# Two sparse expert layers of a perceiver block: logits in the norm stage, token tables by single-pass products, first-layer weights issued in two steps

## The edit

The logits are formed in the norm stage, tile by tile behind the transposes; the mean square of layer 0 is worked out from the moments of the norm instead of by products. Of the first layer's weights, half of `up` is issued in the norm stage, the rest and `down` in the routing stage, with separate semaphores for `up` and `down`. The matrices of the token table are written as fp32r, `in_row` is made in pairs of tiles, for all choices at once, instead of choice by choice, and the multiplication by the token's number goes from VectorE to ScalarE. A token's places come sorted from `max` instead of from a scan and a masked reduction. The arithmetic on the shares moves from ahead of the expert loop into it. A clearing stage is added ahead of the norm `e`. `planes` is False, so the results are still gathered at the end, and the code under `planes` is not built.

```diff
 def norm_stage(...):
+            if rows is not None:                      # vector
+                nc.vector.memset(rows.ranked[:, :, rows.n:rows.n + 8], PAD)
+                ...                                   # layer 0: rows.router = rw0 * rscale
...
+            if rows is not None:
+                dve.wait_ge(logits_done, 1)
+                if rows.layer == 0:
+                    dve.wait_ge(rows.rms_step, 4)
+                    nc.vector.scalar_tensor_tensor(out=rows.logit[:], in0=scored, scalar=1.0 / math.sqrt(D),
+                        in1=rows.rms[:].unsqueeze(2).broadcast_to([P, NT, rows.n]), op0=ALU.mult, op1=ALU.mult)
+                    ...                               # the same into rows.ranked[:, :, 0:rows.n]
+                else:
+                    nc.vector.tensor_tensor(rows.logit[:], scored,
+                                            small(k, "rb1").unsqueeze(1).broadcast_to([P, NT, rows.n]), ALU.add)
...
+            def logits(t):                            # tensor
+                if rows.layer == 0 and t == 0:
+                    pe.wait_ge(rows.scaled_in, 1)
+                pe.wait_ge(h_kept, t + 1)
+                rw = rows.router if rows.layer == 0 else small(k, "rw1").rearrange("p (c e) -> p c e", c=C)
+                for c in range(C):
+                    last = nc.tensor.matmul(turned[:, t, D:D + rows.n], k.h_t[:, c, t * P:(t + 1) * P], rw[:, c, :],
+                                            start=c == 0, stop=c == C - 1)
+                return last
             for t in range(NT):
                 ...
                 last.then_inc(tile_turned, 1)
+                if rows is not None and t:
+                    logits(t - 1)
+            if rows is not None:
+                logits(NT - 1).then_inc(logits_done, 1)

 class Sparse:
+        self.planes = False
+    def load_up(self, sp, parts):
+        for part in parts:
+            own = slice(part * self.n // LOADS, (part + 1) * self.n // LOADS)
+            sp.dma_start(self.up[:, own], self.src[f"up{self.layer}"][:, own]).then_inc(self.up_in, 16)
+
+    def load_down(self, sp):
         for part in range(LOADS):
             own = slice(part * self.n // LOADS, (part + 1) * self.n // LOADS)
-            sp.dma_start(self.up[:, own], self.src[f"up{self.layer}"][:, own]).then_inc(self.weights_in, 16)
-            sp.dma_start(self.down[:, own], self.src[f"down{self.layer}"][:, own]).then_inc(self.weights_in, 16)
+            sp.dma_start(self.down[:, own], self.src[f"down{self.layer}"][:, own]).then_inc(self.down_in, 16)

 def sparse_route(nc, k, m, shared=None):
-        in_row, in_block = sb("in_row", [P, top_n, NT, P]), sb("in_block", [P, top_n, NT, N])
+        W = N + N % 2
+        in_row, in_block = sb("in_row", [P, NT, top_n, P], F32R), sb("in_block", [P, NT, top_n, W])
+        numbered = sb("numbered", [P, NT, top_n, W], F32R)
+        if layer == 0:
+            @block.sync
+            def _(sp):
+                m.load_up(sp, range(LOADS // 2, LOADS))
+                m.load_down(sp)
...
+            act.wait_ge(in_block_done, 1)             # scalar
+            for t in range(NT):
+                last = nc.scalar.activation(numbered[:, t], in_block[:, t], ACT.Identity, scale=number[:, t:t + 1])
+                last.then_inc(numbered_done, 1)
...                                                   # tensor: the logits are taken out
-            pe.wait_ge(in_block_done, 2)
-            for i in range(top_n):
-                pe.wait_ge(in_row_done, i + 1)
-                for t in range(NT):
-                    last = nc.tensor.matmul(token_ps[:, 0:N], in_row[:, i, t, :], in_block[:, i, t, :],
-                                            start=i == 0 and t == 0, stop=i == top_n - 1 and t == NT - 1)
+            for t in range(NT):
+                pe.wait_ge(numbered_done, t + 1)
+                pe.wait_ge(in_row_done, t // 2 + 1)
+                for i in range(top_n):
+                    last = nc.tensor.matmul(token_ps[:, 0:W], in_row[:, t, i, :], numbered[:, t, i, :],
+                                            start=t == 0 and i == 0, stop=t == NT - 1 and i == top_n - 1)
...                                                   # vector: the places
-            nc.vector.tensor_tensor_scan(flat(count[:]), ...)
-            nc.vector.tensor_tensor(nth[:], count[:], m.chosen[:], ALU.mult)
-            nc.vector.tensor_tensor(m.is_kth[:], for_all(nth), ..., ALU.is_equal)
-            nc.vector.tensor_tensor(of_kth[:], m.is_kth[:], for_all(place), ALU.mult)
-            nc.vector.tensor_reduce(place_kth[:], of_kth[:], AX, ALU.add)
-            nc.vector.tensor_tensor(in_block[:], in_block[:], m.constant("number")..., ALU.mult)
+            nc.vector.tensor_tensor(m.placed[:], rank_kept[:], m.chosen[:], ALU.mult)
+            for t in range(NT):
+                nc.vector.max(m.largest[:, t, :], m.placed[:, t, :])
+            for half in range(PAIRS):                 # NT // 2
+                two = slice(2 * half, 2 * half + 2)
+                nc.vector.tensor_tensor(in_row[:, two]..., after..., row_kth[:, two]..., ALU.is_equal)

 def sparse_experts(nc, k, m, func, first=None, shared=None):
-            pe.wait_ge(m.weights_in, 16 * 2 * LOADS)
+            pe.wait_ge(m.up_in, 16 * LOADS)
...
+                if j == 2:
+                    pe.wait_ge(m.down_in, 16 * LOADS)
...                                                   # vector, in the loop over blocks j
+                if j == 4:
+                    weights_kept()                    # kept = prob * chosen and its sum
+                if j == 6:
+                    sums_kept()                       # reciprocal, kept / sum
+                if j == 8:
+                    kth_marked()                      # of_kth = placed == largest
+                if j == 10:
+                    shares()                          # of_kth * kept
+                if j == 12:
+                    shares_summed()

 def perceiver_program(...):
-                norm_stage(nc, k, "c", load=moe.load, rows=moe)
+                def load_part(sp):
+                    moe.load_const(sp)
+                    moe.load_up(sp, range(LOADS // 2))
+
+                norm_stage(nc, k, "c", load=load_part, rows=moe)
...
+        clear_stage(nc)
         moe = Sparse(nc, ctx, 1, src, ctx)
```

More of the change, by code:

```diff
@@ L62 @@
 NPAR = 2 * NS + 1
-E1, TOP1 = 32, 4
-TOP0, LOADS, UNITS_FIRST = 2, 4, 2
+E1, TOP1, TOP0 = 32, 4, 2
+LOADS, UNITS_FIRST, PAD = 4, 2, -1e30
 MOE, _at = {}, 0
-for _name, _n in (("ones", P), ("behind", P), ("upto", E1), ("iota", P), ("number", NT), ("order0", TOP0 * NT),
-                  ("order1", TOP1 * NT)):
+for _name, _n in (("ones", P), ("behind", P), ("upto", E1), ("iota", P), ("after", P), ("number", TOP0 * NT),
+                  ("spare", (T * TOP0 + E0 * (P - 1)) // P)):
     MOE[_name] = (_at, _n)
@@ L145, in norm_stage @@
         tile_turned = ctx.enter_context(nc.semaphore(f"tile_turned_{tag}"))
+        h_kept, logits_done = (ctx.enter_context(nc.semaphore(f"{n}_{tag}")) if rows else None
+                               for n in ("h_kept", "logits_done"))
+        scored = turned[:, :, D:D + rows.n] if rows else None
         block = ctx.enter_context(nc.Block())
@@ L174, in _ @@
                                         ALU.subtract, ALU.mult).then_inc(normed, 1)
+            if rows is not None:
+                dve.wait_ge(logits_done, 1)
+                if rows.layer == 0:
+                    dve.wait_ge(rows.rms_step, 4)
+                    nc.vector.scalar_tensor_tensor(
+                        out=rows.logit[:], in0=scored, scalar=1.0 / math.sqrt(D),
+                        in1=rows.rms[:].unsqueeze(2).broadcast_to([P, NT, rows.n]), op0=ALU.mult, op1=ALU.mult)
+                    nc.vector.scalar_tensor_tensor(
+                        out=rows.ranked[:, :, 0:rows.n], in0=scored, scalar=1.0 / math.sqrt(D),
+                        in1=rows.rms[:].unsqueeze(2).broadcast_to([P, NT, rows.n]), op0=ALU.mult, op1=ALU.mult)
+                else:
+                    nc.vector.tensor_tensor(rows.logit[:], scored,
+                                            small(k, "rb1").unsqueeze(1).broadcast_to([P, NT, rows.n]), ALU.add)
         @block.gpsimd
@@ L180, in _ @@
                                     ALU.pow).then_inc(rstd_done, 1)
+            if rows is not None and rows.layer == 0:
+                pool.wait_ge(rstd_done, 1)
+                nc.gpsimd.tensor_tensor(rows.mean_sq[:], moments[:, :, 1], rstd[:], ALU.mult).then_inc(rows.rms_step, 1)
+                pool.wait_ge(rows.rms_step, 1)
+                nc.gpsimd.tensor_tensor(rows.mean_sq[:], rows.mean_sq[:], rstd[:], ALU.mult).then_inc(rows.rms_step, 1)
+                pool.wait_ge(rows.rms_step, 2)
+                nc.gpsimd.tensor_scalar(rows.mean_sq[:], rows.mean_sq[:], 1e-6, None, ALU.add).then_inc(rows.rms_step, 1)
+                pool.wait_ge(rows.rms_step, 3)
```

(146 more changed lines are left out.)

162 lines of the change are left out of this document (74 added, 88 removed).

## The program it belongs to

```python
def _L0_ffn_ref(x, ...):                    # 8 experts, 2 chosen, hidden 512
    var = jnp.mean(jnp.square(x), axis=-1, keepdims=True)
    r_in = x * rsqrt(var + 1e-06) * rsqrt(d) * router_scale
    logits = jnp.dot(r_in, router_w)
    probs = softmax(logits); _, top_k_idx = lax.top_k(logits, 2)
    ...                                     # chosen probs over their sum, times per_expert_scale
    gate0, gate1 = x @ gating_w[:, 0], x @ gating_w[:, 1]
    return einsum(gelu(gate0) * gate1, linear_w, combine)

def _L1_ffn_ref(x, ...):                    # 32 experts, 4 chosen, hidden 128
    scores = softmax(x @ router_w.T + router_bias)
    topk_scores, topk_idx = lax.top_k(scores, 4)      # over their sum
    expert_out = (silu(x @ gate_w) * (x @ up_w)) @ down_w
    out = sum over the chosen of expert_out * topk_scores
    return out + (silu(x @ sgate_w.T) * (x @ sup_w.T)) @ sdown_w.T

x = x + _L0_xattn_ref(ctx, ctx, _layernorm(x), ...)
x = x + _L0_attn_ref(_layernorm(x), ...)
x = x + _L0_ffn_ref(_layernorm(x), ...)
x = x + _L1_xattn_ref(_layernorm(x), ctx, ...)
x = x + _L1_attn_ref(_layernorm(x), ...)
x = x + _L1_ffn_ref(_layernorm(x), ...)
```

## The kernel as it stood

| | |
|---|---|
| time, median of 3 runs | 2645.23 us (2639.83 to 2648.23) |
| profiled execution: its own time | 2642.34 us |
| its span | 2640.5 us |
| busy: PE, PEld, DVE, ACT, POOL | 89%, 70%, 51%, 36%, 33% |
| mean granted TensorE clock | 0.929 |
| HBM read, written | 124.10 MB, 14.75 MB |
| first routing, first expert's transpose (layer 0) | 374.15 us, 415.06 us |
| logits of layer 1 begin, first expert's transpose | 2432.52 us, 2477.67 us |

### One profiled run, no edit

The page is one execution under the profiler, slowest core; times in us unless marked ns, Lnnn a source line. Parts: engine busy times, 40 slices in busy tenths (PEclk is TensorE's granted clock), DMA queues, the critical chain, the costliest instruction groups (busy, mean ns, idle before and its releaser), DMA issues. The chain is left out here.

```text
span 2640.5 us, 36046 instructions
## 1 busy us (share of the span) xinstructions
PE 2356.5 (89%) x13925; PEld 1846.0 (70%) x13925; DVE 1339.8 (51%) x2466; ACT 952.9 (36%) x2008; POOL 877.3 (33%) x524
## 2 busy tenths in 40 slices
PE   3787748948999999999999999999999998687797
PEld 2454435636888888888888888888888885234684
DVE  4896523233544444444444544444454444796554
ACT  2564111103443443343443433443443443442131
POOL 3553204124524224224223223233233100474355
PEclk7898858979999999999999999999999998777799
DMA  4100053112102102101101111111111005001264
GB/s 100 17 13 3 1 211 110 45 52 78 45 25 71 37 25 61 46 25 59 49 25 59 43 30 59 43 31 55 47 31 53 13 1 207 0 0 40 66 154 113
DMA packets 70728, 141.21 MB, mean 53 GB/s; under 512 B 25040, under 2 KB 43856, under 8 KB 66208
## 3 DMA queue, kind: packets, MB, share of 16 engines
q1 hardware_dynamic: 64128, 121.30, 14.5%
q0 software_dynamic: 6432, 17.57, 3.0%
HBM read 124.10 MB, written 14.75 MB: 53 GB/s over the span
## 5 line engine op out<-in xcount | busy, mean ns | idle before, releaser
L2106 PE MATMUL img_ps<-cn,pt_hi 127*128 127x512 f32 x1536 | 551.0, 400 | 6.5 <-POOL cn L1833 6.4
L2107 PE MATMUL img_ps<-cn,pt_lo 127*128 127x256 f32 x1536 | 429.9, 280 | 0.0
L1831 POOL TENSOR_SCALAR ct<-staged 128x762 fp32r<-128x762 f32 x64 | 136.1, 2127 | 754.1 <-DMA staged<-in_ctx_t 522.2
L2106 PEld LDWEIGHTS img_ps<-cn,pt_hi 127*128 127x128 f32 x1536 | 289.5, 188 | 66.2 <-POOL cn L1833 6.6
L2083 PE MATMUL s_ps<-ct,a_hi 128*128 128x508 f32 x768 | 312.0, 406 | 0.0
L2232 DVE TENSOR_TENSOR pt_lo<-t_ps,pt_hi 127x512 fp32r<-127x512 f32 x384 | 241.6, 684 | 135.4 <-ACT pt_hi L2226 135.4
L2084 PE MATMUL s_ps<-ct,a_hi 128*128 128x508 f32 x768 | 301.2, 392 | 0.0
L2085 PE MATMUL s_ps<-ct,a_lo 128*128 128x508 f32 x768 | 301.1, 392 | 0.0
L2107 PEld LDWEIGHTS img_ps<-cn,pt_lo 127*128 127x128 f32 x1536 | 289.3, 188 | 0.0
L2289 ACT ACTIVATE prob<-s_ps,bias 128x1524 f32<-128x1524 f32 x128 | 196.5, 1535 | 140.8 <-DVE bias L2345 140.8
L2226 ACT ACTIVATE pt_hi<-t_ps 127x512 fp32r<-127x512 f32 x384 | 202.1, 599 | 81.6 <-PE t_ps L2093 77.9
(11 more groups left out here) (365 smaller groups left out, 4018.8 us busy)
## 6 DMA issues: line engine op xcount, KB each, us to landing
staged<-in_ctx_n SPq DMA_DIRECT2D x64, 384.0 KB, 3.2
staged<-in_ctx_t SPq DMA_DIRECT2D x64, 381.0 KB, 3.2
up_all_m<-in_up SPq DMA_DIRECT2D x8, 2048.0 KB, 18.6
sums_m<-y_b SPq DMA_DIRECT2D x86, 128.0 KB, 1.9
down_all_m<-in_down SPq DMA_DIRECT2D x8, 1024.0 KB, 20.6
w_shared<-in_wq SPq DMA_DIRECT2D x7, 1024.0 KB, 5.7
w_shared<-in_wo SPq DMA_DIRECT2D x7, 1024.0 KB, 4.9
win<-in_ctx_near SPq DMA_DIRECT2D x16, 128.0 KB, 2.0
```

The source lines that it names most:

```text
L1831: nc.gpsimd.tensor_scalar(hi, piece, 1.0, None, ALU.mult).then_inc(first.hi_done, 1)
L2106: nc.tensor.matmul(img_ps[:], pt_hi[0:IBLK, j, :], rows[0:IBLK, :, j, :], start=j == 0, stop=False)
L2107: last = nc.tensor.matmul(img_ps[:, D:2 * D], pt_lo[0:IBLK, j, :], rows[0:IBLK, 0, j, :], start=False, stop=j == IB - 1)
```

## Timing with the edit

| | before | after |
|---|---|---|
| time, median of 4 runs each | 2642.53 us (2636.54 to 2648.23) | 2598.25 us (2594.74 to 2602.81) |
| profiled execution: its own time, its span | 2642.34 us, 2640.5 us | 2594.74 us, 2592.8 us |
| mean granted TensorE clock | 0.929 | 0.941 |
| busy: PE, DVE, ACT, POOL | 89%, 51%, 36%, 33% | 90%, 51%, 37%, 34% |
| HBM read | 124.10 MB | 124.21 MB |

What follows compares the result with a forecast made beforehand. The prediction took the kernel between a normed x and the first expert, in the two sparse layers, for a serial chain whose savings reach the end. Terms: -29 + 3 - 4 - 9 - 1 + 1 + 1 = -38 us, to 2607 us, range 2596 to 2620.

Steps and rivals of the forecast that it cites:

- The weights and the early logits: Layer 0, norm stage to routing: stores no longer behind 12 MB, logits join transposes; first routing step 29 us earlier.
- Gathers beside the remaining weights: Layer 0, start of the experts: gathers share the DMA engines with the other 8 MB of weights; 3 us lost.
- Token tables and the place chain: Sparse layers' routing: one pass instead of two saves 4 us in layer 0, 9 in layer 1; shorter place chain 1 us.
- Early logits in layer 1: Layer 1 routing: give nothing, as the shared products that follow hold TensorE until after the choice.
- Shares in the expert loop: Expert loop: the share arithmetic moved into it costs 1 us.
- The added clearing stage: Clearing stage added by the change: costs 1 us.
- The way to end slower: Attention stage: clock 3% lower over some 1,500 us gives back 45 us, ending at 2652 us; slower 0.02.

## Afterwards

### Why the prediction was right, and which steps missed

Forecast: 38 us less, 2607 us, in the range 2596 to 2620 us. Measured: 44 us less, 2598.25 us. The main cause was called. In the kernel before, the end of the norm stage waited for row stores whose issue was held up behind 12 MB of expert weights (22.97 us for eight stores, 3.66 us after), and the logits of the first expert layer were begun only after that end. With both mended, the time from the start of the normalisation to the first expert's transpose fell from 64.7 to 33.7 us: 31 us, most of the gain.

- **The weights and the early logits, forecast 29 us together.** The time from the normalisation to the logits fell from 41.6 us to 10.7 us, with 0.4 us more up to the counting: 30.5 us. With the weights in two steps and nothing else of the first layer changed, the logits came 19.0 us earlier and the kernel took 24 us less. With the whole change but the weights in one step, the counting came 16.9 us earlier (27.9 us after the normalisation, 44.8 us before). The two overlap, since early logits are of no use while the stores still hold the stage: with both in place, going back to one step cost 13.7 us there, and the gathers gave back 3.5 us. Half of the products taken off the routing stage are the logits, which moved, and half the sums of squares, which are gone; neither was tried without the other.
- **Gathers beside the remaining weights, forecast 3 us lost.** 3.7 us: the first rows came 8.1 us after the table, not 4.4 us, with 423 GB/s of traffic; with the weights in one step it was 4.6 us. The Trainium skill ("DMA: Bandwidth & Descriptors", section "Queues, rings and completion order") says that a DMA engine takes turns between the queues that have work, a packet at a time. The trace agrees as far as it shows this: the first gather, issued on GpSimd's queue at 373.91, took 6.9 us (3.2 us before) and landed at 380.7, ahead of the last weight transfer, issued on SyncE's queue at 360.76 and landed at 382.9.
- **Token tables and the place chain, forecast 4 us in layer 0, 9 us in layer 1 and 1 us for VectorE.** The table says which token stands in each row of the blocks. From the counting of the chosen to the table it was 4.2 us less in layer 0 and 10.3 us less in layer 1. The products fell from 6.99 to 3.56 us and from 13.89 to 7.01 us, and writing the matrices in f32 again lengthened the two stretches by 3.4 and 6.9 us. The other 4 us are put down to VectorE, by its rows and not by a run: the multiplication by the token's number, 2.26 us in layer 1, went to ScalarE, and the scan and masked sums are gone.
- **Early logits in layer 1, forecast to give nothing: missed.** They cost 2.5 us. The forecast took the shared expert's products, which follow the logits on TensorE, for the limit, but not that their own start is put back. Transposes and logits together took TensorE 10.1 us at a granted clock of 0.50; before, they took 3.60 us and 4.75 us, the logits at 0.78. The stage ended only after the bias addition, so the shared products began 11.3 us after the normalisation, not 9.3 us, and ended 2.5 us later. With these logits back in the routing stage they began at 9.4 us again.
- **Shares in the expert loop, forecast 1 us lost: missed.** The loop of layer 1 (63 blocks) took 109.8 to 110.9 us with the arithmetic on the shares inside, 111.4 to 112.1 us with it ahead of the loop. VectorE's 1.2 us operations found room. Whether the gain of about 1 us comes from the move was not tried.
- **The added clearing stage, forecast 1 us lost.** From the last sum of the cross-attention stage to the first statistics of the next norm it was 0.9 us, 0.3 us before: 0.6 us.
- **What the sum left out.** The two profiles are 47.7 us apart. The stretches that the forecast had terms for make 40 us of it (31.0 us in layer 0 up to the first expert, 7.8 us in layer 1's routing, 1.6 us in its loop), and under 1 us lies elsewhere. The remaining 6.4 us fell in code that the change leaves alone. Of these, 3.2 us ahead of the first expert layer are luck: eight executions of the same work spread over 341.8 to 350.5 us. The other 3.2 us lie in the scan layer, where eight products took 6.49 us before and 3.59 us after: in both profiles of the unchanged kernel TensorE's clock fell to 0.50 in the 3.2 us without work ahead of them, in six profiles of six other kernels it stayed at 1.00. The order of that layer's own loads was tried and is not the reason, which stays open. The Trainium skill ("TensorE: Matmul & The Clock Gate", section "What's actually happening") says that a kernel's count of slow matmuls varies from run to run. The start of the kernel agrees: over its first 50 us the granted clock was 0.82 in one profile of the unchanged kernel and 0.87 in the other. The scan layer's 2 of 2 against 6 of 6 does not look like it.
- **The way to end slower**, a lower clock over the attention stage, did not come: from its norm to its last sum it was 1626.8 us, 1626.9 us before, with 1.00 granted over most of it in both.

### What to carry to other kernels

A stage that all engines leave together ends with its slowest queue, and a queue of DMA issues counts: small stores put behind large loads hold every engine, though nobody needs the loads yet. Issue ahead of such stores only what can move in the time the stage takes anyway (here 4 MB of the 12), and the rest at the start of the next stage; what then still moves when the first gathers start has its own price, 3.7 us here. Moving work forward pays only where the engine that takes it has idle time there; where that engine is the limit just behind, as TensorE with the shared products, it stays where it was.

### What was not expected of the hardware

- The issue of a transfer can block long before the data are needed, and only from some amount on: nine transfers of 12 MB were issued in 4.3 us (345.07 to 349.32), and the eight stores behind them took 22.97 us; behind 4 MB they took 3.66 us, and six transfers of 8 MB 2.8 us.
- An fp32r product with only 24 or 64 columns took half of what the f32 one did: 0.22 us at the 0.50 clock, for one recorded matmul and one 128x128 weight load, where f32 had two of each.
- TensorE's clock in code that was not changed differed between kernels: after the same 3.2 us without work, products took 1057 ns with 0.50 granted in both profiles of the kernel before, and 592 ns with 1.00 granted in one profile each of six others.
